# Attention heads stacked in two row groups of the array, scores issued one head ahead

### What does this kernel compute?

```python
x = x + layernorm(attn(layernorm(x), Wq, Wk, Wv))      # 16 heads of 8, softmax(q k / sqrt(128)) v
x = x + layernorm(ffn(layernorm(x), ...))
# in ffn, for m in (0, 1):
scores = jnp.einsum('mbhtk,mbhsk->mbhts', q, kk) / jnp.sqrt(KD)
attn   = jax.nn.softmax(scores, axis=-1)
ctx    = jnp.einsum('mbhts,mbhsk->mbthk', attn, v)
# then routing, two of eight experts per batch entry, gelu, residual
```

### What was edited?

Heads are stacked in pairs: an even head on rows 0 to 47, the odd one beside it on rows 64 to 111, with the two rows of shift or ones on rows 48, 49 and 112, 113. The stacks hold 8 slices of 256 columns, and no row between is zeroed or read. The matmuls of scores take 48 rows, those of shifted scores 50. In program order a matmul of the shifted scores of head h is followed by one of the scores of head h + 1; the scores of head 0 of the next instance stand at head 15. The loads of one instance become twelve, the shift rows of eight heads go by two DMAs of four heads each, and the order of heads in the projection weights follows (`STACK_ORDER`).

```diff
-SHIFT = 126
+STACK = 48
+ROWS = 64
+AHEAD = {"maxima A0": ("A", 1), "attend A0": ("A", 2), ..., "B0": ("A", 3), "B1": ("B0", 1), "A": ("B1", 1), ...}
-        qs = [sb(f"qs{i}", [128, H, T], BF16) for i in range(3)]
-        ks = [sb(f"ks{i}", [128, H, T], BF16) for i in range(3)]
+        qs = [sb(f"qs{i}", [128, HALF, T], BF16) for i in range(3)]
+        ks = [sb(f"ks{i}", [128, HALF, T], BF16) for i in range(3)]
 ...  (stack_heads, on SyncE)
-                        sp.dma_start(dst[r][KD * c:KD * (c + n), :, :],
-                                     scratch[r, first:first + n].rearrange("c d h n -> (c d) h n")).then_inc(stacked[r], 16)
+                        for u in range(2):
+                            sp.dma_start(dst[r][ROWS * u + KD * c:ROWS * u + KD * (c + n), :, :],
+                                         scratch[r, first:first + n, :, u].rearrange("c d h n -> (c d) h n")).then_inc(stacked[r], 16)
 ...
-                last = pe.matmul(s_ps[h % 2][:, q * T:(q + 1) * T], qs[r][0:SHIFT, h, q * 128:(q + 1) * 128],
-                                 ks[r][0:SHIFT, h, :], start=True, stop=True)
+                last = pe.matmul(s_ps[h % 2][:, q * T:(q + 1) * T], qs[r][base:base + STACK, h // 2, q * 128:(q + 1) * 128],
+                                 ks[r][base:base + STACK, h // 2, :], start=True, stop=True)
 ...
-                last = pe.matmul(e_ps[h % 2][:, q * T:(q + 1) * T], ks[r][:, h, q * 128:(q + 1) * 128],
-                                 qs[r][:, h, :], start=True, stop=True)
+                last = pe.matmul(e_ps[h % 2][:, q * T:(q + 1) * T], ks[r][base:base + STACK + 2, h // 2, q * 128:(q + 1) * 128],
+                                 qs[r][base:base + STACK + 2, h // 2, :], start=True, stop=True)
 ...
                 for h in heads_of(attend, maxima, last):
-                    if attend and real(k, attend[1]):
-                        shifted_scores(k, *attend, h)
-                    if maxima and real(k, maxima[1]):
-                        scores(k, *maxima, h)
+                    for q in range(QT):
+                        if attend and real(k, attend[1]):
+                            shifted_scores(k, *attend, h, q)
+                        if h < H - 1 and maxima and real(k, maxima[1]):
+                            scores(k, *maxima, h + 1, q)
+                        if h == H - 1 and name in AHEAD and real(k, AHEAD[name][1]):
+                            scores(k, *AHEAD[name], 0, q)
 ...  (send_shift, on ScalarE's queue)
-                act.dma_start(qs[ring3(kind, k, off)][top:top + 2, half * HALF:(half + 1) * HALF, :],
-                              shiftrow[:, half, :]).then_inc(shift_in[half], 16)
+                for u in range(2):
+                    act.dma_start(qs[ring3(kind, k, off)][ROWS * u + STACK:ROWS * u + STACK + 2, half * 4:(half + 1) * 4, :],
+                                  shiftrow[HALF * u:HALF * (u + 1), half, :]).then_inc(shift_in[half], 16)
 ...  (start, on VectorE: the six memsets of the stacks)
-                clear(ks[b])
```

More of the change, by code:

```diff
@@ L52 @@
 HEAD_ORDER = [half + 2 * g + odd for half in (0, HALF) for odd in range(2) for g in range(4)]
-SHIFT = 126
+STACK = 48
+ROWS = 64
+STACK_ORDER = [HEAD_ORDER[2 * (p % HALF) + p // HALF] for p in range(H)]
 RUNS = ((0, 1), (1, 2), (3, 3))
@@ L71 @@
          ("maxima B0", None, ("B0", 0), None))
+AHEAD = {"maxima A0": ("A", 1), "attend A0": ("A", 2), "maxima B0": ("B1", 0), "B0": ("A", 3), "B1": ("B0", 1), "A": ("B1", 1),
+         "first B0": ("B0", 1), "first B1": ("B1", 1), "second B0": ("B0", 2), "second B1": ("B1", 2)}
 SLOTS = (("B0", ("B0", 0), ("B1", 0), ("A", 2)), ("B1", ("B1", 0), ("A", 3), ("B0", 0)), ("A", ("A", 3), ("B0", 1), ("B1", 0)))
@@ L216, in sandwich_kernel @@
         row3 = sb("row3", [3, NM * 128], BF16)
-        onerow = sb("onerow", [2, H * T], BF16)
+        onerow = sb("onerow", [2, HALF * T], BF16)
         BQ, BK, BV, G1, B1, G2, B2, RW = 0, 2, 4, 6, 7, 8, 9, 10
-        qs = [sb(f"qs{i}", [128, H, T], BF16) for i in range(3)]
-        ks = [sb(f"ks{i}", [128, H, T], BF16) for i in range(3)]
+        qs = [sb(f"qs{i}", [128, HALF, T], BF16) for i in range(3)]
+        ks = [sb(f"ks{i}", [128, HALF, T], BF16) for i in range(3)]
         vext = [sb(f"vext{i}", [128, QT * H * VSTEP]) for i in range(3)]
@@ L227, in sandwich_kernel @@
         rest = sb("rest", [128, 2 * T])
-        rowmax = sb("rowmax", [128, 2, QT, HALF])
-        shift = sb("shift", [128, 2, QT, 2 * HALF], BF16)
+        rowmax = sb("rowmax", [128, 2, QT, 2, HALF // 2])
+        shift = sb("shift", [128, 2, QT, 2, 2, HALF // 2], BF16)
         shiftrow = sb("shiftrow", [2 * HALF, 2, T], BF16)
@@ L254, in sandwich_kernel @@
         misc = {b: ctx.enter_context(nc.psum_tensor(f"misc{b}", [128, 512], F32)) for b in "XY"}
-        scratch = nc.dram_tensor("part_scratch", (3, 6, KD, H, T), BF16, kind="Internal").ap()
+        scratch = nc.dram_tensor("part_scratch", (3, 6, KD, 2, HALF, T), BF16, kind="Internal").ap()
         def part(r, p):
@@ L272, in sandwich_kernel @@
         passed = {e: sem(f"passed_{e}") for e in ("dve", "pool", "sp")}
-        zeroed = sem("zeroed")
         ones_in = sem("ones_in")
@@ L384, in ones_rows @@
             def ones_rows(i):
-                sp.dma_start(ks[i][SHIFT:SHIFT + 2, :, :], onerow[:, :].rearrange("p (h n) -> p h n", h=H)).then_inc(ones_in, 16)
+                for base in (0, ROWS):
+                    sp.dma_start(ks[i][base + STACK:base + STACK + 2, :, :],
+                                 onerow[:, :].rearrange("p (h n) -> p h n", h=HALF)).then_inc(ones_in, 16)
             def store_parts(k, kind, off):
@@ L391, in store_parts @@
                 alone(sp, passed["sp"])
-                wait(sp, stacked[r], 96 * turn3(kind, k, off))
-                sp.dma_start(scratch[r].rearrange("c d h n -> (d h) c n"), parts[r][:, :, :]).then_inc(parts_out[r], 16)
+                wait(sp, stacked[r], 192 * turn3(kind, k, off))
+                sp.dma_start(scratch[r].rearrange("c d u h n -> (d u h) c n"), parts[r][:, :, :]).then_inc(parts_out[r], 16)
             def stack_heads(k, kind, off):
@@ L419, in _ @@
                 store_parts(0, "A", b)
-                sp.wait_ge(zeroed, 2 * b + 2)
                 stack_heads(0, "A", b)
             sp.wait_ge(onerow_set, 1)
-            sp.wait_ge(zeroed, 6)
             for i in range(3):
@@ L624, in work @@
                     for q in range(QT):
-                        last = pe.transpose(ps[0:2 * HALF, q * 128:(q + 1) * 128], shift[:, half, q, :], identb[:, :])
+                        last = pe.transpose(ps[0:2 * HALF, q * 128:(q + 1) * 128], shift[:, half, q].rearrange("p u s h -> p (u s h)"), identb[:, :])
                     last.then_inc(shift_ps, 1)
@@ L679, in work @@
                     last.then_inc(mix_ps, 1)
[L681 to L686, removed]
-                    last = pe.matmul(s_ps[h % 2][:, q * T:(q + 1) * T], qs[r][0:SHIFT, h, q * 128:(q + 1) * 128],
-                                     ks[r][0:SHIFT, h, :], start=True, stop=True)
-                last.then_inc(s_ready, 1)
@@ L691, in shifted_scores, with scores @@
[L691 to L696, removed]
-                    last = pe.matmul(e_ps[h % 2][:, q * T:(q + 1) * T], ks[r][:, h, q * 128:(q + 1) * 128],
-                                     qs[r][:, h, :], start=True, stop=True)
-                last.then_inc(e_ready, 1)
+            def scores(k, kind, off, h, q):
+                i, r, base = place(kind, k, off), ring3(kind, k, off), ROWS * (h % 2)
+                if q == 0:
+                    if h == 0:
+                        pe.wait_ge(stacked[r], 192 * (turn3(kind, k, off) + 1))
+                    wait(pe, s_max, 16 * i + h - 1)
+                last = pe.matmul(s_ps[h % 2][:, q * T:(q + 1) * T], qs[r][base:base + STACK, h // 2, q * 128:(q + 1) * 128],
+                                 ks[r][base:base + STACK, h // 2, :], start=True, stop=True)
+                if q == QT - 1:
+                    last.then_inc(s_ready, 1)
@@ new lines, in shifted_scores @@
+            def shifted_scores(k, kind, off, h, q):
+                i, r, base = place(kind, k, off), ring3(kind, k, off), ROWS * (h % 2)
+                if q == 0:
+                    if h % HALF == 0:
+                        pe.wait_ge(shift_in[h // HALF], 32 * (i + 1))
+                    wait(pe, e_done, 16 * i + h - 1)
+                last = pe.matmul(e_ps[h % 2][:, q * T:(q + 1) * T], ks[r][base:base + STACK + 2, h // 2, q * 128:(q + 1) * 128],
+                                 qs[r][base:base + STACK + 2, h // 2, :], start=True, stop=True)
+                if q == QT - 1:
+                    last.then_inc(e_ready, 1)
@@ L727, in run_slot @@
             def run_slot(k, name, attend, maxima, last):
+                if name in ("maxima A0", "maxima B0"):
+                    for q in range(QT):
+                        scores(k, *maxima, 0, q)
```

(33 more changed lines are left out.)

### What did one profiled run look like?

The page is one execution under the profiler, slowest core; times in us unless marked ns, Lnnn a source line. Parts: engine busy times, 40 slices in busy tenths (PEclk is TensorE's granted clock), DMA queues, the critical chain, the costliest instruction groups (busy, mean ns, idle before and its releaser), DMA issues.

```text
span 943.5 us, 25039 instructions
## 1 busy us (share of the span) xinstructions
PE 859.4 (91%) x7652; PEld 508.5 (54%) x7652; DVE 722.6 (77%) x1865; ACT 637.8 (68%) x1384; POOL 263.8 (28%) x412
## 2 busy tenths in 40 slices
PE   3688699999999999999999999999999997878995
PEld 2243355555555555555555565655555554534885
DVE  7675678888888888878787878787978795753666
ACT  2167267787878777777777777777786775646652
POOL 5102413232423233323232322323222122100233
PEclk9999799999999999999999999999999999989998
DMA  5522543435344343534434342534344224120011
GB/s 151 102 64 75 107 71 70 79 61 89 62 82 71 73 79 68 82 69 73 79 69 83 64 88 51 85 66 73 67 85 68 53 53 87 34 35 3 12 40 40
DMA packets 56534, 65.18 MB, mean 69 GB/s; under 512 B 5723, under 2 KB 50396, under 8 KB 51868
## 3 DMA queue, kind: packets, MB, share of 16 engines
q1 hardware_dynamic: 54754, 63.74, 36.1%
q10 hardware_dynamic: 1728, 0.79, 0.4%
HBM read 42.69 MB, written 20.97 MB: 67 GB/s over the span
## 4 chain that ended last, share of the span: by engine, by line
PE 66%; DMA 14%; issue 5%; DVE 5%; ACT 4%; POOL 2%; SPq 1%; DVEq 1%; ACTq 0%; POOLq 0%
PE e_ps L697 18%; PE o_ps L715 17%; PE s_ps L687 15%; DMA qs<-shiftrow 10%; PE miscY L638 4%; DMA ks<-part_scratch 3%; PE miscX L613 3%; ACT probs L814 2%; PE miscX L678 2%; PE miscY L644 2%; PE miscY L625 2%; DVE rowmax L1035 2%; PE miscX L669 1%; DMA part_scratch<-parts 1%; PE o_ps L771 1%
## 5 line engine op out<-in xcount | busy, mean ns | idle before, releaser
L1035 DVE TENSOR_REDUCE rowmax<-s_ps 128x2 f32<-128x512 f32 x768 | 516.4, 686 | 153.7 <-PE s_ps L687 148.3
L814 ACT ACTIVATE probs<-e_ps 128x512 f32<-128x512 f32 x768 | 444.0, 597 | 188.1 <-PE e_ps L697 182.2
L687 PE MATMUL s_ps<-ks,qs 126*128 126x256 bf16 x1536 | 302.8, 279 | 22.4 <-DMA ks<-part_scratch 16.0
L697 PE MATMUL e_ps<-qs,ks 128*128 128x256 bf16 x1536 | 300.3, 278 | 23.2 <-DMA qs<-shiftrow 14.7
L715 PE MATMUL o_ps<-probs,vext 128*32 128x256 f32 x3072 | 247.7, 395 | 0.1
L697 PEld LDWEIGHTS e_ps<-qs,ks 128*128 128x128 bf16 x1536 | 119.4, 99 | 166.2 <-ACT probs L814 94.2
L687 PEld LDWEIGHTS s_ps<-ks,qs 126*128 126x128 bf16 x1536 | 149.9, 100 | 55.9 <-DVE rowmax L1035 18.7
L715 PEld LDWEIGHTS o_ps<-probs,vext 128*32 128x32 f32 x3072 | 60.7, 108 | 82.8 <-issue 77.6
L355 POOL TENSOR_TENSOR rest<-qk,parts 128x512 f32<-128x512 f32 x46 | 54.1, 1176 | 137.3 <-ACT parts L854 137.3
L363 POOL TENSOR_TENSOR parts<-rest,parts 128x512 bf16<-128x512 f32 x46 | 53.2, 1156 | 3.7
L499 POOL TENSOR_SCALAR var_epsa<-mva 128x2 f32<-128x2 f32 x16 | 3.5, 220 | 162.7 <-DVE mva L1086 162.7
(11 more groups left out here) (127 smaller groups left out, 859.0 us busy)
## 6 DMA issues: line engine op xcount, KB each, us to landing
part_scratch<-parts SPq DMA_DIRECT2D x48, 384.0 KB, 2.7
qs<-part_scratch SPq DMA_DIRECT2D x48, 192.0 KB
ks<-part_scratch SPq DMA_DIRECT2D x48, 192.0 KB
qs<-part_scratch SPq DMA_DIRECT2D x48, 128.0 KB
ks<-part_scratch SPq DMA_DIRECT2D x48, 128.0 KB
qs<-part_scratch SPq DMA_DIRECT2D x48, 64.0 KB
ks<-part_scratch SPq DMA_DIRECT2D x48, 64.0 KB
out<-result SPq DMA_DIRECT2D x16, 128.0 KB, 1.8
```

The costliest lines, as they stand in the source:

```text
L687: last = pe.matmul(s_ps[h % 2][:, q * T:(q + 1) * T], qs[r][0:SHIFT, h, q * 128:(q + 1) * 128], ks[r][0:SHIFT, h, :], start=True, stop=True)
L697: last = pe.matmul(e_ps[h % 2][:, q * T:(q + 1) * T], ks[r][:, h, q * 128:(q + 1) * 128], qs[r][:, h, :], start=True, stop=True)
L814: act.activation(probs[:, h, :], e_ps[h % 2][:, :], ACT.Exp).then_inc(e_done, 1)
L1035: dve.tensor_reduce(rowmax[:, h // HALF, :, h % HALF:h % HALF + 1], s_ps[h % 2][:, :].rearrange("p (q n) -> p q n", q=QT), AX_X, ALU.max). ...
```

### How fast was the old version?

| what | value |
|---|---|
| median of 3 runs | 940.39 us (940.23 to 941.66) |
| the profiled execution | 945.52 us, span 943.5 us |
| TensorE matmul busy | 859.4 us, 91% |
| TensorE weight load busy | 508.5 us, 54% |
| VectorE busy | 722.6 us, 77% |
| ScalarE busy | 637.8 us, 68% |
| GpSimd busy | 263.8 us, 28% |
| mean granted TensorE clock | 0.979 |

### Did it help?

The kernel now needs 12.1% more time.

The changed kernel takes 1054.7 us (median of four runs, 1049.55 to 1056.8) against 940.31 us before: the ratio is 1.121, 95% interval 1.117 to 1.126. The forecast was 870 us.

What follows compares the result with a forecast made beforehand. The prediction took TensorE to bound the middle of the kernel, with VectorE the next floor. 940.4 us less 67 us from overlapping matmuls and 3 us of zeroing made 870 us, range 828 to 918.

Steps and rivals of the forecast that it cites:

- TensorE bounds the loop before the change: Middle of the kernel: TensorE is the bound, 294.07 of 300 us busy, against VectorE 248.82 and ScalarE 230.44.
- Score and shifted-score matmuls run two at a time, up to 0.22 us a head less: Attention loop: neighbouring matmuls on different row halves mostly overlap, up to 169 us of TensorE work, 3.5 us a slot.
- VectorE's busy share is the next floor, and then 1.4 us per slot of 16 heads is won, 67 us: Attention loop: VectorE's 0.83 share lets at most some 124 us go; 1.4 us off each of 48 slots taken.
- The doubled transfers lengthen the landing, 14 us at worst: Shift row, 4.75 us from issue to matmul: two transfers, perhaps 0.3 us more for half of the 96.
- Fewer rows at the same columns cost nothing more: Score matmuls: the change keeps the columns and drops the zero rows between heads; no cost was counted for this.
- The clock: Middle of the kernel: TensorE's granted clock read as 1.00 (2.4 GHz); no change of it was counted.
- overlap that fails as the strongest way to a slower kernel: Score matmuls: halves don't overlap, doubled shift transfers add 14 us, less the zeroing 951 us; slower given 0.08.
- The zeroing at the start, 3 us: Kernel start: zeroing of the stacks, 1.76 us for one of six, goes; 3 us of it counted on the path.

### Why was the prediction wrong?

The change made the kernel 12% slower, 940.3 to 1054.7 us. The main cause is the new order of the score matmuls, 54 us, and next to it the second transfer of the shift rows, 36 us: each was tried by itself on the kernel before, and together they are 90 of the 114 us, if they add. Few rows cost more on top, and what sharing the array won did not make up for it.

- **The new order costs 54 us.** Put on the old full-row stacks it took 996.6 us against 942.9 us, at a clock of 0.98. Scores one head ahead wait for a reduction that VectorE has not finished, and the rest of TensorE's program waits behind them (37 us, measured by itself: 977.1 us against 939.9 us); alternating the single matmuls puts half of the current head's shifted scores behind this wait too.
- **The second shift transfer costs 36 us.** With the shift rows of the kernel before sent in two transfers instead of one, it took 975.8 us against 939.9 us. ScalarE issues each in 0.62 us, the first under a running exponential, the second not, and stands idle 0.7 to 0.9 us. TensorE's waits for the rows to land grew from 14.7 to 22.6 us in that run. In the changed kernel, issuing the second one head later gave back 55 us (999.3 us).
- **Few rows cost time even at the full clock.** With only the rows cut to 48 and 50 on the kernel before, 282 heads passed from 300 to 600 us at a clock of 1.00, where 294 had passed: about 33 us over 768 heads, an estimate from the two traces. TensorE was 99% busy. In that stretch a matmul over all 128 rows and columns starts 0.20 us after the last narrow one ahead of it, instead of 0.11 us after the last full-row one.
- **Few rows can leave the clock at its lower level once it is there.** The same kernel took 1048.7 us in the fastest of four runs and 1405.7 us in the slowest. In the profiled one its matmuls ran at half pace until 293 us and again behind 907 us, with TensorE busy throughout from 175 to 275 us and from 915 to 950 us. But they did not bring a full clock down by themselves: from 300 to 900 us it held. Each of the 30 falls in the loop of the changed kernel comes right after TensorE has idled for about a quarter to a half of the time (1.75 of 5 us before the fall at 367 us). Those waits come with the order and the issue: with the second transfer issued one head later the falls were 15. With full rows and two transfers TensorE idled 1.55 of 5 us in one place and the clock held, so the rows seem to matter for the falls as well, as far as one such place can show. And with full rows the clock was back within 11 us of every fall in the profiled runs of the kernel before, of the order alone and of the two transfers alone, the fall at their end left out.

The first three sum to 123 us against the measured 114 us, so that the clock's loss and the gain of sharing the array would nearly cancel. This is a rough balance: the terms need not add, and no run held the clock up without adding work. The clock's share can be estimated from the changed kernel's own trace, and the answer depends on what one takes for the full clock. From 395 to 435 us, at 1.00, 36 heads pass, 1.11 us each, and from 300 to 600 us, at 0.85, 255 heads, 1.18 us each; times 768 heads that would be some 50 us for the clock. But that stretch has fewer waits than others. Over all stretches at the full clock between 316 and 606 us, 208 us together, a head takes 1.17 us, and 1.23 us in the 82 us at the lower level (by VectorE's busy time in them, 118.5 and 44.5 us, at 0.665 us a head), which would make it some 12 us. So the clock's share is 10 to 50 us by this trace, no larger than the order's. The runs that added work agree: with every narrow matmul issued twice the clock from 300 to 600 us came back from 0.85 to 0.97, and the kernel took 1093.1 us; with full-row matmuls added it came back to 1.00, and 1078.5 us. Neither was faster than the change.

What sharing won seems to lie at the lower level. With the order put back on the new stacks, so that few matmuls could share the array, a head took 1.7 us there against 1.23 us, but 1.06 us at the full clock against 1.11 to 1.17 us; the order differs between the two as well. The times of that kernel, 1069.5 to 1137.9 us, were no better.

Point by point:

- *TensorE bounds the loop before the change*: right. It was 294 of 300 us busy, and every edit that put a wait in front of it cost time.
- *Score and shifted-score matmuls run two at a time, up to 0.22 us a head less*: right as far as TensorE goes. They start 0.01 us apart, and from a head's first matmul to the product behind its four it is 0.33 us instead of 0.53 us. The Trainium skill, "TensorEngine Tiling (Array Packing)", section "Key Properties", says that different tiles can load and multiply in parallel; by that rule, the trace agrees.
- *VectorE's busy share is the next floor, and then 1.4 us per slot of 16 heads is won, 67 us*: this is the step that failed. A busy share is a floor only for an engine that is fed early enough. The buffers of scores are two deep, so a head ahead uses up the slack that let VectorE and TensorE run apart, and the wait of the one became the wait of all. The prediction counted what the order lets run together and put what it makes wait at nothing; that price was 54 us.
- *The doubled transfers lengthen the landing, 14 us at worst*: mis-sized, and its place was only part of it. With two transfers alone the cost is 36 us, and the trace shows ScalarE standing still while it issues. The shifted-score matmuls of the changed kernel wait 4.0 us in all for the shift rows to land, less than the 14.7 us before.
- *Fewer rows at the same columns cost nothing more*, which the prediction took for granted: so it is for the matmuls themselves at the full clock, 0.23 us a pair, but not for the steps between them and the matmuls over all rows and columns, some 33 us.
- *The clock*: the prediction took 2.4 GHz for granted, because the clock stood at 1.00 in the stretch it read. It named overlap that fails as the strongest way to a slower kernel. The overlap held; the order, the issue, the rows and the clock made it slower.
- *The zeroing at the start, 3 us*: not tested by itself.

Left open is why few rows leave the clock low, and why the kernel with the rows alone cut scatters from 1048.7 to 1405.7 us. That TensorE's idling comes ahead of the falls is seen in every one of the changed kernel's loop. That it is not what keeps the clock down is shown by stretches of 25 us and more at 0.50 in which TensorE was busy throughout.

### What carries over to other kernels?

Before packing narrow matmuls side by side in a kernel that TensorE bounds, price what the packing asks for elsewhere: each added transfer costs its 0.62 us of issue on the engine that issues it, and an order that runs ahead of a two-deep buffer costs the slack between engines. Time the narrow matmuls alone first, since a kernel whose full-row matmuls held 2.4 GHz may not hold it with 48 rows, and count the steps between narrow and full-row matmuls. If a second transfer is needed, issue it one head later, where it hides under work that is already running: that was worth 55 us here. And ask of a lower clock what the time per head is at either level before calling it the cause: here it looked like the main loss on the page and was not.

### What did the runs show of the hardware that was not expected?

- Cutting the rows of two matmul groups from 126 and 128 to 48 and 50, at the same columns, took a kernel from 940.4 us to 1048.7 us at best and 1405.7 us at worst, with TensorE 96% busy in the profiled run. The Trainium skill, "TensorE: Matmul & The Clock Gate", section "What's actually happening", says that the clock follows how busy TensorE has been. By that rule the falls agree, each behind idle time of TensorE. But with few rows the clock also stayed at its lower level under a TensorE busy throughout, for 35 us of that run (915 to 950 us) and for 25 us and more in another; there the measurement decides.
- At the full clock, the step from a matmul over 48 rows to one over all 128 rows and columns behind it takes 0.20 us start to start, where it takes 0.11 us from one over 126 rows.
- The clock of a view can be wrong: it read 1.00 from 150 to 175 us of that run, where the trace has no entry for it, while pairs of matmuls took 0.40 to 0.42 us instead of 0.23 us. The durations of matmuls tell the clock where the record doesn't.
- The same 63.7 MB on queue q1 held the DMA engines for 36.1% of the span before and 20.7% after, though the loads of an instance went from six to twelve. None of it showed as time, since the loads were not the bound.
